# One multiplication of a LayerNorm handed from VectorE to GpSimd, with new order tables, in a four-layer graph network on eight cores

## The diff under test

The step `z1`, which multiplies u1 (128 x 256) by the inverse deviation of each row, moves from DVE's list to POOL's, which has computed that deviation. Its semaphore moves with it, and those who waited for it (`u1`, `rs1`, PE's `x1t`) wait for the new one. The wait and the small addition `folded()` that stood before batch 0's `z1` go before batch 0's `st1`. The tables of order are replaced, on all engines.

```diff
-        dve = sems("dve", ["e2", "st1", "z1", "rinv", "oT", "st2", "n2", "st3", "t4", "u4", "st4", "bnH", "xn"])
+        dve = sems("dve", ["e2", "st1", "rinv", "oT", "st2", "n2", "st3", "t4", "u4", "st4", "bnH", "xn"])
...
-        pool = sems("pool", ["spread", "rs1", "x1", "x1b", "rs2", "rs3", "xb3", "xn", "rs4", "save"])
+        pool = sems("pool", ["spread", "rs1", "z1", "x1", "x1b", "rs2", "rs3", "xb3", "xn", "rs4", "save"])
...
             def rs1(b, par):
 
-                wait(g, dve["z1"], b)
+                wait(g, pool["z1"], b)
                 g.wait_ge(dve["st1"], b + 1)
                 g.tensor_tensor(rs[0][:], ve[0][:], nhalf[:, 0:J], ALU.pow).then_inc(pool["rs1"], 1)
+
+            def z1_(b, par):
+
+                g.wait_ge(pool["rs1"], b + 1)
+                wait(g, pe["x1t"], b - 1)
+                g.tensor_tensor(z1[par][:], u1[par][:], rs[0][:].unsqueeze(2).broadcast_to([P, J, D]), ALU.mult)\
+                 .then_inc(pool["z1"], 1)
...
             def x1t(b, par):
 
-                pt.wait_ge(dve["z1"], b + 1)
+                pt.wait_ge(pool["z1"], b + 1)
                 wait_bank(hb_before, HB_FREED, "x1t", b)
                 turned(Hb, z1[par]).then_inc(pe["x1t"], 1)
...
-                wait(d, dve["z1"], b - 1)
+                wait(d, pool["z1"], b - 1)
                 chain(d.scalar_tensor_tensor(u1[par][:], U[:, b], cs[:, 0:1], Wm[:, b], ALU.mult, ALU.add))
 
             def dst1(b, par):
 
+                if b == 0:
+                    folded()
                 chain.sync()
...
-
-            def dz1(b, par):
-
-                if b == 0:
-                    folded()
-                d.wait_ge(pool["rs1"], b + 1)
-                wait(d, pe["x1t"], b - 1)
-                d.tensor_tensor(z1[par][:], u1[par][:], rs[0][:].unsqueeze(2).broadcast_to([P, J, D]), ALU.mult)\
-                 .then_inc(dve["z1"], 1)
```

Of the tables, POOL's periodic one shows the kind of change (before, then after):

```diff
-    "POOL": [("rs1", 3), ("spread", 0), ("x1", 2), ("rs2", -1), ("x1b", 1), ("xb3", -2), ("rs1", 4), ("xb3", -1),
-        ("rs3", -4), ("rs2", 0), ("x1", 3), ("rs3", -3), ("rs4", -4), ("x1b", 2), ("spread", 1), ("xn", -4),
-        ("rs3", -2), ("rs4", -3), ("rs2", 1), ("spread", 2), ("x1", 4), ("xn", -3), ("rs1", 5), ("xb3", 0),
-        ("rs3", -1), ("rs4", -2), ("x1b", 3), ("rs2", 2), ("spread", 3), ("x1", 5), ("xn", -2), ("rs1", 6),
-        ("rs4", -1), ("xn", -1), ("xb3", 1), ("x1b", 4)],
+    "POOL": [("rs3", -2), ("rs4", -3), ("rs2", 1), ("xb3", 0), ("x1", 4), ("spread", 2), ("xb3", 1), ("x1b", 3),
+        ("xn", -3), ("rs4", -2), ("rs1", 5), ("z1", 5), ("rs3", -1), ("rs2", 2), ("spread", 3), ("rs1", 6),
+        ("z1", 6), ("x1", 5), ("x1b", 4), ("xn", -2), ("x1b", 5), ("rs1", 7), ("xb3", 2), ("spread", 4), ("rs4", -1),
+        ("x1", 6), ("xn", -1), ("rs2", 3), ("z1", 7), ("x1b", 6), ("xb3", 3), ("rs1", 8), ("rs3", 0), ("x1", 7),
+        ("rs2", 4), ("rs3", 1), ("spread", 5), ("rs4", 0), ("z1", 8), ("xn", 0)],
```

More of the change, by code:

```diff
@@ L81 @@
 ORDER_A = {
[10 rows of a table removed]
-        ("gelu", -4), ("agg", -5), ("gelu", -3), ("R", 0), ("gelu", -2), ("gelu", -1), ("v", 2), ("S2", 1),
[16 rows of a table removed]
[8 rows of a table added]
+        ("S3", -3), ("qk", -2), ("gelu", -8), ("agg", -9), ("gelu", -7), ("R", -4), ("gelu", -6), ("gelu", -5),
[18 rows of a table added]
     "SP": [("ldx", 0), ("ldx", 2)]}
 LATE = {
-    "PE": {("P0", 0): 1, ("qk", 0): 1, ("qk", 1): 1, ("qk", 2): 1, ("v", 0): 1, ("v", 2): 1, ("x1t", 0): 2,
+    "PE": {("P2", 0): 1, ("S", 1): 1, ("qk", 0): 1, ("qk", 1): 1, ("qk", 2): 1, ("v", 0): 1, ("x1t", 0): 2,
         ("x1t", 3): 1},
[L114 to L117, removed]
+    "ACT": {("P2", 0): 1, ("R", 0): 1, ("qk", 0): 1, ("qk", 1): 1, ("x1t", 0): 2, ("x1t", 1): 1, ("x1t", 2): 1,
+        ("x1t", 6): 1},
+    "POOL": {("rs1", 0): 1, ("rs1", 3): 1, ("rs1", 4): 1, ("x1", 1): 1, ("x1", 2): 2, ("x1b", 1): 1, ("z1", 2): 1}}
 ENDING = {
[30 rows of a table removed]
-        ("gelu", 30), ("gelu", 31), ("l1", 26), ("l1", 27), ("agg", 28), ("l1", 28), ("agg", 29), ("agg", 30),
[20 rows of a table removed]
-        ("t4", 31), ("u4", 31), ("bnH", 26), ("bnH", 27), ("st4", 31), ("bnH", 28), ("bnH", 29), ("bnH", 30),
-        ("bnH", 31)],
[12 rows of a table removed]
-ORDER_D = {
[12 rows of a table removed]
[30 rows of a table added]
+        ("gelu", 30), ("gelu", 31), ("l1", 26), ("l1", 27), ("agg", 28), ("agg", 29), ("l1", 28), ("agg", 30),
[19 rows of a table added]
+        ("u4", 31), ("st4", 31), ("bnH", 28), ("bnH", 29), ("bnH", 30), ("bnH", 31)],
[14 rows of a table added]
+ORDER_D = {
[11 rows of a table added]
         ("g", 0), ("wo", 3), ("g", 1), ("n6", 0), ("g", 2), ("n6", 1), ("g", 3), ("n6", 2), ("n6", 3), ("u0", 0),
         ("u0", 1), ("u1", 0), ("u0", 2), ("u1", 1), ("u0", 3), ("u1", 2), ("u1", 3)],
[1 row of a table removed]
[1 row of a table added]
         ("g", 1), ("g", 2), ("g", 3)]}
@@ L692, in pxn @@
                     g.tensor_scalar(X[:, b, :, :], Xn[par][:], 1.0, 0.0, ALU.mult, ALU.add).then_inc(pool["save"], 1)
-            bodies("POOL", {"spread": spread_sums, "rs1": rs1, "x1": x1, "x1b": x1_bo, "rs2": rs2, "rs3": rs3, "xb3": pxb3, "rs4": rs4, "xn": pxn},
+            bodies("POOL", {"spread": spread_sums, "rs1": rs1, "z1": z1_, "x1": x1, "x1b": x1_bo, "rs2": rs2, "rs3": rs3, "xb3": pxb3, "rs4": rs4, "xn": pxn},
                    LATE["POOL"],
@@ L1609, in l1 @@
                         chain(e) if c < HC - 1 else e.then_inc(dve["bnH"], 1)
-            steps = {"u1": du1, "st1": dst1, "z1": dz1, "e2": de2, "rec": rec, "oT": PV, "st2": dst2, "n2": dn2, "st3": dst3, "t4": dt4, "u4": du4, "st4": dst4, "bnH": l1}
+            steps = {"u1": du1, "st1": dst1, "e2": de2, "rec": rec, "oT": PV, "st2": dst2, "n2": dn2, "st3": dst3, "t4": dt4, "u4": du4, "st4": dst4, "bnH": l1}
             for h in range(HEADS):
```

## The computation

```python
xp = jnp.einsum('mn,bnf->bmf', L_norm, x)
h = _layernorm(xp @ Wc + bc, g1, be1)          # the first LayerNorm
x1 = jax.nn.relu(h) + x
q, k, v = heads(x1 @ Wq), heads(x1 @ Wk), heads(x1 @ Wv)   # 4 heads of 32
scores = jnp.einsum('bhnd,bhmd->bhnm', q, k) / np.sqrt(hd)
attn = jax.nn.softmax(jnp.where(adjacency > 0, scores, -1e9), axis=-1)
o = jnp.einsum('bhnm,bhmd->bhnd', attn, v)
x2 = _layernorm(x1 + o @ Wo + bo, g2, be2)
m = gelu(x2 @ W1 + b1) @ W2 + b2
out = _layernorm(x2 + m, g3, be3)
x = _layernorm(x + out)
```

## Baseline

| | |
|---|---|
| time, median of 3 runs | 585.66 us (576.04 to 607.26) |
| time of the profiled execution | 575.81 us |
| span of the profiled execution, slowest core | 573.7 us |
| spans of the eight cores | 571.5 to 573.7 us |
| PE busy | 531.8 us (93%) |
| ACT busy | 420.7 us (73%) |
| DVE busy | 401.4 us (70%) |
| POOL busy | 260.8 us (45%) |
| share of PE in the chain that ended last | 63% |

### Its profile

How to read it: one execution, slowest core, us unless ns; L and a number is a source line. 1 busy time by engine, 2 the same in 40 slices (tenths; PEclk the granted TensorE clock), 3 DMA queues, 4 the chain that set the end, 5 groups by cost and what they waited for, 6 DMA issues and landing times.

```text
span 573.7 us, 13309 instructions; the slowest of 8 cores (571.5 to 573.7 us)
## 1 busy us (share of the span) xinstructions
PE 531.8 (93%) x3987; PEld 429.8 (75%) x3987; DVE 401.4 (70%) x1684; ACT 420.7 (73%) x1188; POOL 260.8 (45%) x520
## 2 busy tenths in 40 slices
PE   4999999889999999999999999999997798899996
PEld 3998987658768877878778778777875545796895
DVE  5421466669879879978988988997878544573466
ACT  1544497788798888888889799799782694537674
POOL 1321463345775665665655654763766100420112
PEclk9999999999999999999999999999999999899998
DMA  8940000011011011011001010010000000001001
GB/s 257 332 147 1 1 3 1 2 38 39 2 39 38 2 38 39 2 38 39 2 29 48 1 39 1 2 38 1 2 1 2 1 1 0 2 27 47 1 1 38
DMA packets 14359, 19.23 MB, mean 34 GB/s; under 512 B 976, under 2 KB 10832, under 8 KB 13648
## 3 DMA queue, kind: packets, MB, share of 16 engines
q1 hardware_dynamic: 14288, 18.38, 10.4%
HBM read 17.33 MB, written 1.05 MB: 32 GB/s over the span
## 4 chain that ended last, share of the span: by engine, by line
PE 63%; ACT 13%; DVE 10%; issue 9%; POOL 5%; POOLq 0%; DVEq 0%; ACTq 0%
ACT Ex L788 5%; PE bank L1093 5%; PE bank L986 5%; PE bank L1324 5%; PE bank L1214 5%; PE bank L1084 4%; PE bank L1014 4%; PE bank L1048 4%; PE bank L1141 4%; PE bank L1035 3%; PE bank L1152 3%; PE bank L1187 3%; PE bank L1111 3%; PE bank L971 2%; PE bank L1040 2%
## 5 line engine op out<-in xcount | busy, mean ns | idle before, releaser
L788 ACT ACTIVATE Ex<-bank,nmax 128x256 f32<-128x256 f32 x256 | 119.4, 487 | 24.7 <-DVE nmax L1527 24.7
L1527 DVE CUSTOM_DVE_ANT_0 bank<-bank,MaskBias 128x256 f32<-128x256 f32 x256 | 100.7, 457 | 24.9 <-PE bank L1084 24.5
L619 POOL TENSOR_TENSOR rs<-ve,nhalf 128x2 f32<-128x2 f32 x104 | 73.8, 710 | 8.1
L1093 PE MATMUL bank<-ident,Ex 128*128 128x128 f32 x512 | 70.3, 274 | 2.7 <-ACT Ex L788 2.7
L801 ACT ACTIVATE PTs<-bank 128x512 f32<-128x512 f32 x128 | 70.9, 649 | 0.9 <-PE bank L1093 0.8
L1093 PEld LDWEIGHTS bank<-ident,Ex 128*128 128x128 f32 x512 | 58.9, 141 | 10.2 <-ACT Ex L788 6.0
L618 POOL TENSOR_TENSOR ve<-mv,eps 128x2 f32<-128x2 f32 x104 | 20.8, 200 | 89.9 <-DVE mv L1479 89.9
L788 ACT ACTIVATION_READ_ACCUMULATOR Ex<-bank,nmax 128x1 f32 x256 | 56.0, 219 | 0.0
L1476 DVE BATCH_NORM_STATS2 bn<-bank 128x6 f32<-128x128 f32 x144 | 35.4, 288 | 16.4 <-PE bank L1123 6.6
L606 POOL TENSOR_TENSOR Hall<-first,Yt 128x512 f32<-128x512 f32 x16 | 20.4, 1274 | 47.4 <-ACT Yt L735 47.4
L629 POOL TENSOR_TENSOR rs<-ve,nhalf 128x2 f32<-128x2 f32 x32 | 22.9, 717 | 36.6 <-DVE ve L1501 36.6
(11 more groups left out here) (253 smaller groups left out, 1346.5 us busy)
## 6 DMA issues: line engine op xcount, KB each, us to landing
Tring<-in_xT SPq DMA_DIRECT2D x16, 256.0 KB, 2.8
Xring<-in_x SPq DMA_DIRECT2D x16, 256.0 KB, 3.3
Hall<-in_xT SPq DMA_DIRECT2D x1, 2048.0 KB, 20.5
weights<-in_weights SPq DMA_DIRECT2D x1, 1152.0 KB, 11.9
Hall<-in_xT SPq DMA_DIRECT2D x1, 1024.0 KB, 14.3
Wih<-in_L_gnn_WihT SPq DMA_DIRECT2D x1, 1024.0 KB, 21.5
Whh<-in_L_gnn_WhhT SPq DMA_DIRECT2D x1, 1024.0 KB, 23.7
Hall<-in_xT SPq DMA_DIRECT2D x1, 768.0 KB, 9.1
```

The source lines that it names most:

```text
L619: return g.tensor_tensor(out_, tmp, nhalf[:, 0:n_], ALU.pow)
L788: e = a.activation(Ex[h][:, j, :], Hd[h][:, j * N:(j + 1) * N], ACT.Exp, scale=-1.0, bias=nmax[:, h, j:j + 1], accum_out=rsum[par][:, j, h ...
L1093: mm = pt.transpose(Hd[h][:, k * N + j * P:k * N + (j + 1) * P], Ex[h][:, j, k * P:(k + 1) * P], ident[:])
L1527: e = d.tensor_tensor_reduce(o, o, MaskBias[:, j, :], -1.0, LARGEST, ALU.add, ALU.min, nmax[:, h, j:j + 1])
```

## On the chip

Run time went up by 1.4%.

The kernel after takes 583.47 us, the median of 5 executions (583.21 to 584.22); the kernel before takes 576.54 us in the same comparison (574.92, 576.04, 576.54, 585.66 and 607.26). The ratio is 1.0136, with a 95% interval of 1.0114 to 1.0158: slower by 1.4%, within 2%, where a gain of 2 us had been forecast. Executions in which cores are held at a lowered clock are left out of the ratio where a kernel has others, and as all five of the changed kernel had such cores, the ratio sets a lowered clock against a full one.

What follows compares the result with a forecast made beforehand. TensorE was taken to bound the pipeline over the batches, busy 67.96 to 68.38 of each 70 us. The engine shifts nearly cancel and the new order gains 1 or 2 us: 576 less 2 is 574 us, range 567 to 584 us.

Steps and rivals of the forecast that it cites:

- The sum: Whole kernel: 576 us, the shortest time and the profiled one, less 2 us, is 574 us.
- a few tenths: Later parts of the program: work unchanged, and new tables there may move the time by a few tenths.
- the lighter VectorE and the fuller GpSimd: Batch pipeline: 13.5 us less on VectorE shortens its chains, 23.3 us more on GpSimd delays x1T and Xn; nearly cancelling.
- the new order 1 or 2 us: Pipeline over the batches and its drain: the new order gains 1 or 2 us of TensorE's idle time.
- Two terms: Batch pipeline: the changed VectorE and GpSimd loads nearly cancel; the new order gains 1 or 2 us with the drain.
- strongest way to slower: GpSimd work ahead of x1T or Xn delays TensorE 0.4 us each, 13 us, giving 589 us; over 2% slower: 0.07.
- Two sizes: Batch pipeline: 727 ns per multiplication on GpSimd; GpSimd then busy about 49 of 70 us, VectorE about 55.

## Afterwards

### Why the prediction was wrong

In this part a pair is two neighbouring cores (0 and 1, 2 and 3, 4 and 5, 6 and 7), and it is called lowered when the mean granted clock of its cores was under 0.98.

**What was measured.** The changed kernel came at 583.47 us where 574 us, with a range of 567 to 584 and a gain of 2 us, had been forecast; 583.47 lies just inside the range, but the ratio of 1.0136 (1.0114 to 1.0158) is on the other side of 1 from the forecast.

**The main cause is TensorE's clock, and not a wait that the change made.** In each of the five executions at least one pair was lowered (11 of 20 pairs in all), in the profiled one to 0.81 from about 495 us nearly to the end, and the slowest core sets the time. In the profiled execution six cores at 0.81 spanned 580.1 to 581.4 us, and the two at full clock 571.6 and 570.2 us. The last stage, from the first product of layer 2 to the end, took 96.1 us at 0.81 and 85.3 us at full clock, and 85.2 us before. On the slowest core of each kernel it went from 86.7 us (85.2 and a moment at half clock) to 96.2 us, 9.5 us more, while the pipeline gained 1.6 us: that is the loss of 7.7 us between the spans of 573.7 and 581.4 us. Run unedited on another chip, where the clock stayed up, the same program took 573.75 us against 575.79 us before, a ratio of 0.9962 (0.9949 to 0.9975).

**The step that failed.** The sum was the shortest time of before, 576 us, less 2 us, with the later parts of the program taken as unchanged but for "a few tenths", as their work is unchanged. At full clock that is right (85.2 and 85.3 us). But it took their speed for granted with their work, and put the lowered clock, which is worth some 10 us in that stage, at nothing without a reason.

**The warning was in the times.** The three times of before were 576.04, 585.66 and 607.26 us, and the prediction took the shortest as its base without asking what made the others. On the first chip of the later runs the kernel before took 585.9 us in the median of 7 executions, six of which had a lowered pair, and 576.71 us in the one without; 585.66 fits the former. A forecast that rests on such a base should have said that a 10 us step lies above it, which the changed kernel may meet as well. Which executions of a kernel meet it is in part luck of the draw: in the comparison that gave 1.0136 all five of the changed kernel did, and three of five of the kernel before took 574.92 to 576.54 us.

**The gain of 1 to 2 us came, but not as it was reckoned.** TensorE's work from the first transposition of the first LayerNorm to the last full product of layer 1 took 384.4 to 384.7 us before and 382.6 to 383.1 us after, where 1 or 2 us had been forecast for the pipeline and its drain. It is also what the full-clock comparison gives: 575.79 less 573.75 is 2.0 us. Where both kernels met the lowered clock, 585.9 less 583.6 is 2.3 us. The prediction, though, let the lighter VectorE and the fuller GpSimd nearly cancel, and gave the new order 1 or 2 us. With the multiplication moved alone, and the tables of before, the kernel took 578.41 us against 575.86 (ratio 1.0044, 1.0028 to 1.0060): that stretch grew to 387.5 us, and TensorE's wait on x1T, the first LayerNorm's result with the input added, in 115 to 400 us from about 4 to 7.2 us. With the new tables the wait is 4.0 us. So the move costs about 3 us in the pipeline and the tables return some 5. Two terms were mis-sized, 0 for a loss of 3 and 2 for a gain of 5, and that they add up to the 2 us of the forecast is luck.

**The way to slower.** The prediction's strongest way to slower was that a multiplication put ahead of x1T at every batch delays TensorE, by 13 us in all. The move alone showed this mechanism, at 3 us. GpSimd had been busy for only 42.6 to 42.9 of 70 us, so that there was room for most of the longer list; that this is why the rest cost nothing is argued and not shown.

**Two sizes.** The multiplication was put at 727 ns on GpSimd, from the addition of two full tiles; it took 613 ns. VectorE was said to be busy for about 55 of 70 us after the change and GpSimd for 49; they were busy for 57.9 to 59.9 and 43.2 to 48.2 us. The first was an error of the sum: 10.9 us of multiplications in 285 us of the pipeline are 3 us in 70, not 6. Neither bounded anything.

**What the clock depends on** is settled in part. On the first chip of the later runs the kernel before had 9 of 28 pairs lowered and the changed one 14 of 16; the kernel before with only the new order of layers 2 and 3, and the changed one with only the old order there, had 13 of 16 each. On two other chips it was 1 of 64 before and, on one of them, 1 of 24 after. So it differs by chip, or by the moment of the run, as each chip ran in one sitting; and where the lowered clock is common, either part of the new order went with more lowered pairs. Counted by executions the difference is small there, 4 of 4 against 6 of 7, and why the share of pairs rises is open. It is not the half clock that TensorE's gap ahead of the stage brings: with four matmuls put into the gap no traced core fell to half clock there, and 5 of 20 pairs were lowered, no more than in the kernel before; and with the new order of layers 2 and 3 alone, cores that had been at half clock for a moment were lowered all the same. Whether the values matter wasn't shown: with zeros in layers 2 and 3 the kernel took 572.92 and 572.45 us, but on chips where the lowered clock was rare with real values too.

The Trainium skill, in "TensorE: Matmul & The Clock Gate", Part 1, describes a peak-current limiter that takes a die to 13/16 of the clock once three of its cores run dense matmuls. The level agrees with the trace, whose 0.81 is 0.8125. That page of the Trainium skill has it take the whole die; here cores 6 and 7 were at 0.81 while cores 4 and 5 of the same die kept 1.00 (but for a moment at half clock), and one execution had only cores 2 and 3 in it, so the measurement decides for pairs. By that rule alone all eight cores, with TensorE busy for 93% of the span on each, would have been at 0.81 in every run, which the mean clocks of 0.991 to 1.000 on all eight cores in the traced execution of the 573.75 us run contradict.

### What to carry to other kernels

Read the span and the clock of every core before a stage is explained: where one program ends at 570 us on some cores and at 581 us on others, and the late ones have the lower clock, the 11 us are not the order's. Compare two kernels at like clocks, core with core or on a chip where neither is lowered, as a gain of 0.4% can be told as a loss of 1.4% otherwise. When an operation is moved to an idler engine, try the tables around it anew: here the move alone cost 0.4%, and with new tables it gained 0.4%.

### What the runs showed of the hardware

- Beside full and half clock there is a third level of TensorE's granted clock, 0.81 (1.95 of 2.4 GHz). In the traced executions that had it, it set in 9 to 14 us after the start of the last stage and held until the last 4 us of the span or less. The 128x128 matmul went from 275 to 308 ns and the 128x256 one from 380 to 437 ns, 12 and 15%. The stage grew from 85.3 to 96.2 us; from the onset on, 10.6 us into the stage, that is 74.7 to 85.6 us, 15%, where the clock alone would make it 23%.
- It was met by neighbouring pairs of cores, each on its own: in 256 pairs of 64 executions there was none with one core lowered and the other not.
- TensorE was busy for 93% of the span on every core of the two kernels, and for about 68 of each 70 us at full clock from 180 to 390 us; in the traced executions the 0.81 came only behind that, in layers 2 and 3. It is not bound to that stage: in untraced executions of 592 to 654 us some pairs had a mean clock of 0.82 to 0.95 over the whole span.
- On GpSimd, a product of a 128x256 tile with a broadcast operand took 613 ns, the sum of two full tiles 725 ns, and VectorE's product of the former kind 421 ns.
